# Attention kernel on 8 cores: a new order of the weight loads, and a first gate product taken in quarters of the contraction

### What does this kernel compute?

```python
xn = layernorm(x)                                   # x: (4, 4096, 1024) f32, no gamma or beta
q, k, v = split(xn @ W_qkv)                         # 16 heads of 64
q, k = layernorm(q) * gamma + beta, layernorm(k) * gamma + beta   # per head
attn = softmax(einsum('bqhd,bkhd->bhqk', q * SCALE, k))           # in windows of 64 tokens
s = (attn @ v) @ W_proj + b_proj
g = silu(xn @ sign(W_ffn).T)
return x + s * g
```

### What was edited?

The constants are loaded by ScalarE's own queue, with a small Exp behind them. Pieces and x tiles are loaded in another order: a gate piece, two x tiles, more gate pieces, then q, then k; ten staging buffers for the first 24 pieces (bprojf is one more) and five for the rest. The first gate product (`f0`) of tiles 0 to 3 is split into four parts `f0_0` to `f0_3`, of two matmuls each, and a part waits only for its own piece of weights. The scaling `wm` goes from GpSimd to ScalarE. For the last tile the second projection half is split into two of 256 columns (p2, p3), bias times gate (`bg`) is added to x ahead of the projection (`bx`), and the gate is multiplied in PSUM (`pg`). negM, S16 and r16 get four buffers for two, and all orders are new.

```diff
-NS = NOWN + 6
+NLATE = NOWN + 2
+NS = NLATE + 5
+N1 = 24
 RS = 6
 QK = ('q0', 'q1', 'k0', 'k1')
-DENSE = QK + ('v0', 'v1', 'f0', 'f1', 'p0', 'p1')
+DENSE = QK + ('v0', 'v1', 'f0', 'f1', 'p0', 'p1', 'p2', 'p3')
+COLS = {'0': slice(0, 512), '1': slice(512, 1024), '2': slice(512, 768), '3': slice(768, 1024)}
...
-xnT.0 xnT.1 xnT.2 f0.1 f0.2 xnT.3 f0.0 f0.3 q0.1 q0.0 q0.3 v0.2 v0.1 v0.0 q0.2 v0.3 q1.1 q1.2 q1.0 q1.3 f1.1 f1.3 qT.0
...
-p0.12 k1.14 sc.13 q0.14 k0.14 k0.15 q0.15 av.13 k1.15 q1.15 v0.14 p0.11 sc.14 v1.14 v0.15 v1.15 sc.15 f0.15 p0.13
-PT.15 av.14 f0.14 av.15 p1.13 aT.15 f1.14 p1.14 p0.14 p0.15 p1.15 f1.15
...
+xnT.0 f0_0.0 xnT.1 xnT.2 f0_1.0 xnT.3 f0_2.0 f0_3.0 f0_0.2 f0_1.2 f0_2.2 f0_0.1 f0_0.3 f0_3.2 f0_1.1 f0_2.1 f1.3 f1.0
+f0_1.3 f0_2.3 f0_3.3 f0_3.1 f1.1 q0.1 q0.3 q0.2 f1.2 q1.3 q1.1 q1.0 q1.2 q0.0 qT.1 k0.0 qT.3 k0.3 qT.2 v1.2 k0.1 k1.0
+qT.0 k1.2 k1.1 v0.2 k0.2 kT.0 k1.3 sc.0 v0.0 kT.1 v1.1 kT.3 xnT.4 v1.0 sc.1 kT.2 v0.3 q1.4 av.0 k1.4 v0.1 sc.3 k0.4
...
+p0.12 f1.14 f0.14 f0.13 sc.14 p1.12 q1.15 q0.15 av.13 k1.15 v1.14 v0.14 p0.13 p1.13 v1.15 av.14 v0.15 sc.15 f0.15
+f1.15 PT.15 p1.14 av.15 p0.14 aT.15 p0.15 p2.15 p3.15
...
-sg.0 sg.2 sg.3 lnx.1 rsx.1 lnx.2 rsx.2 sg.1 lnx.0 rsx.0 xnTe.0 xnTe.1 xnTe.2 lnx.3 rsx.3 si0.1 si0.2 xnTe.3 si0.0
...
+sg.5 lnx.0 rsx.0 sg.0 lnx.1 rsx.1 xnTe.0 sg.4 sg.3 xnTe.1 lnx.2 rsx.2 sg.1 lnx.3 rsx.3 sg.2 xnTe.2 sg.6 xnTe.3 si0.0
+wm.2 sg.7 si0.2 wm.3 si1.3 wm.1 si1.0 wm.0 si0.3 si0.1 wm.7 wm.4 si1.1 sq0.1 wm.5 wm.6 sq0.3 lq0.1 sq0.2 eq0.1 lq0.3
+wm.8 eq0.3 wm.11 si1.2 lq0.2 sq1.3 eq0.2 wm.14 wm.10 sq1.1 wm.9 lq1.3 eq1.3 lq1.1 eq1.1 sq1.0 sq1.2 wm.12 lq1.0 eq1.0
...
-bn.0 agg.0 bn.1 agg.1 bn.2 agg.2 xn.1 wr.3 xn.0 wr.0 xn.2 bn.3 agg.3 wr.2 xn.3 wr.1 wr.7 rq0.1 wr.4 mq0.1 rq0.3 rq0.0
...
-aE0.15 aE1.15 sb1.13 sb1.14 sb0.14 sb0.15 gm0.15 ga0.15 sb1.15 gm1.15 ga1.15
...
+bn.0 agg.0 bn.1 xn.0 agg.1 xn.1 bn.2 agg.2 bn.3 xn.2 agg.3 xn.3 wr.2 wr.3 wr.1 wr.0 wr.7 wr.4 wr.5 wr.6 rq0.1 wr.8
+rq0.3 wr.11 rq0.2 mq0.1 mq0.3 wr.14 wr.10 wr.9 mq0.2 rq1.3 rq1.1 mq1.3 mq1.1 wr.12 rq1.0 rq1.2 wr.13 mq1.0 mq1.2 qTe.1
...
+aE1.13 rq0.15 mq1.15 rk1.15 mq0.15 mk1.15 sb0.13 qTe.15 sb1.13 kTv.15 aE0.14 aE1.14 mx1.15 mx0.15 sm1.15 sm0.15 rcp.15
+bg0.15 bx0.15 sb1.14 aE1.15 aE0.15 bg1.15 sb0.14 bx1.15 pg0.15 ga0.15 pg2.15 pg3.15 ga2.15 ga3.15
...
-gs.0 wm.3 ws.3 dv0.1 wm.0 ws.0 wm.2 ws.2 wm.1 ws.1 wm.7 ws.7 wm.4 ws.4 wm.6 ws.6 wm.5 ws.5 wm.8 ws.8 wm.10 ws.10 wm.9
-ws.9 wm.11 ws.11 wm.12 ws.12 wm.15 ws.15 dv1.15 dp1.4 dp0.108 wm.14 ws.14 wm.13 ws.13 gm1.0 ga1.0 gm0.0 ga0.0 gm0.1
...
+gs.0 ws.2 ws.3 ws.1 ws.0 ws.7 ws.4 ws.5 ws.6 dv1.15 ws.11 ws.8 ws.14 ws.10 ws.9 dv0.14 ws.12 dp1.15 dp0.12 ws.13 ws.15
+gm1.0 ga1.0 gm0.0 ga0.0 gm0.1 ga0.1 gm1.1 ga1.1 gm0.3 ga0.3 gm1.2 ga1.2 gm0.2 ga0.2 gm1.3 ga1.3 gm1.4 ga1.4 gm0.4
...
-x.0 stf.0 stf.2 stf.3 x.1 x.2 stq.3 stf.1 c.0 stq.0 x.3 stq.2 stq.1 stq.7 stq.4 stf.4 stq.6 stq.5 stf.7 stq.8 stq.10
-stq.9 stf.6 stf.5 stq.11 c.1 stq.12 stq.15 stq.14 stq.13 x.4 x.5 dv.1 dP.1 dx.5 dv.0 dP.0 dv.2 da.0 dq.4 dP.2 dv.3
...
+stf.5 x.0 x.1 stf.0 stf.4 stf.3 x.2 x.3 stf.1 stf.2 stf.6 stq.2 stf.7 stq.3 stq.1 stq.0 stq.7 stq.4 stq.5 stq.6 stq.8
+stq.11 stq.14 stq.10 stq.9 stq.12 stq.13 stq.15 c.1 x.4 x.5 dP.0 dv.0 dP.1 dv.2 da.0 dx.5 dv.1 dk.4 dP.2 dv.3 dP.3
...
-dv.14 y.11 dv.15 da.14 y.13 ya.15 y.14 yb.15
...
+dv.14 da.14 dv.15 y.13 y.14 ya.15 yc.15 yd.15
...
-    groups = [k for k in pe if k[0] in DENSE]
+    stores = [k for k in sp if k[0] in ('y', 'ya', 'yc', 'yd')]
+
+    groups = [(n[:2], t) for n, t in pe if n[:2] in DENSE and n[2:] in ('', '_0')]
...
-    slot_st = {k: i % NS for i, k in enumerate(pieces)}
-    prev_st = {k: pieces[i - NS] for i, k in enumerate(pieces) if i >= NS}
-    fill_st = {k: i // NS + 1 for i, k in enumerate(pieces)}
+    slot_st = {k: i % NS if i < N1 else (i - N1) % NLATE for i, k in enumerate(pieces)}
+    prev_st, fill_st, last_st = {}, {}, {}
+    for k in pieces:
+        s = slot_st[k]
+        if s in last_st:
+            prev_st[k] = last_st[s]
+        fill_st[k] = fill_st[prev_st[k]] + 1 if k in prev_st else 1
+        last_st[s] = k
+
+    SLOT = {n: NOWN + i for i, n in enumerate(('b', 's', 'kT', 'E', 'PT', 'a', 'at'))}
...
-        stage += [b[:, 0:2 * D].bitcast(F32) for b in (kT_all, *pairs.values())]
+        stage += [bprojf[:, :]]
+        stage += [b[:, 0:2 * D].bitcast(F32) for b in
+                  (pairs['s_bf'], kT_all, pairs['E_sb'], pairs['PT_sb'], pairs['a_sb'], pairs['at_sb'])]
...
+        def wait_consumed(engine, k):
+
+            if k[0] == 'stf':
+                engine.wait_ge(done_s, CS[('sg', k[1])])
+            else:
+                engine.wait_ge(done_g, CG[('ws', k[1])])
+
+        def wait_unstaged(engine, name, t):
+
+            if t < 2 and SLOT[name] in last_st:
+                wait_consumed(engine, last_st[SLOT[name]])
...
-                elif t == 0:
-                    sync.dma_start(out=cst[:, :], in_=cst_d).then_inc(cst_loaded, 16)
-                    sync.dma_start(out=eye[:, :], in_=eye_d).then_inc(eye_loaded, 16)
-                    sync.dma_start(out=gb4[:, :], in_=gb4_d).then_inc(gb_loaded, 16)
-                else:
+                else:
+                    wait_unstaged(sync, 'b', 0)
                     sync.dma_start(out=bprojf[:, :], in_=bproj_d).then_inc(b_loaded, 16)
...
-                    gpsimd.wait_ge(done_g, CG[('wm', t)])
+                    if ('wm', t) in CG:
+                        gpsimd.wait_ge(done_g, CG[('wm', t)])
+                    else:
+                        gpsimd.wait_ge(done_s, CS[('wm', t)])
...
-            def e_gm(t, h):
-                c = slice(h * 512, (h + 1) * 512)
-                vector.wait_ge(done_v, CV[(f'sb{h}', t)])
+            def e_bg(t, h):
+                for k in normed[-2:]:
+                    vector.wait_ge(done_v, CV[('r' + k[0], k[1])])
+                wait_once(vector, b_loaded)
                 vector.wait_ge(done_s, CS[(f'si{h}', t)])
-                return vector.tensor_tensor(out=s_bf[t % 2][:, c], in0=s_bf[t % 2][:, c], in1=g_sb[t % NG][:, c], op=ALU.mult)
+                c = COLS[str(h)]
+                return vector.tensor_tensor(out=sq_sb[h][:, :], in0=g_sb[t % NG][:, c], in1=bprojf[:, c], op=ALU.mult)
+
+            def e_bx(t, h):
+                vector.wait_ge(done_v, CV[(f'bg{h}', t)])
+                vector.wait_ge(done_v, CV[('xn', t)])
+                c = COLS[str(h)]
+                return vector.tensor_tensor(out=x_sb[t % NX][:, c], in0=sq_sb[h][:, :], in1=x_sb[t % NX][:, c], op=ALU.add)
+
+            def e_pg(t, h):
+                c = COLS[str(h)]
+                b = P_A[bank_a[(f'p{h}', t)]][:, 0:c.stop - c.start]
+                vector.wait_ge(done_t, CT[(f'p{h}', t)])
+                vector.wait_ge(done_s, CS[('si' + '0111'[h], t)])
+                return vector.tensor_tensor(out=b, in0=b, in1=g_sb[t % NG][:, c], op=ALU.mult)
 
             def e_ga(t, h):
-                c = slice(h * 512, (h + 1) * 512)
-                vector.wait_ge(done_v, CV[(f'gm{h}', t)])
-                return vector.tensor_tensor(out=x_sb[t % NX][:, c], in0=s_bf[t % 2][:, c], in1=x_sb[t % NX][:, c], op=ALU.add)
+                c = COLS[str(h)]
+                vector.wait_ge(done_v, CV[(f'pg{h}', t)])
+                vector.wait_ge(done_v, CV[('bx' + '0111'[h], t)])
+                return vector.tensor_tensor(out=x_sb[t % NX][:, c], in0=P_A[bank_a[(f'p{h}', t)]][:, 0:c.stop - c.start],
+                                            in1=x_sb[t % NX][:, c], op=ALU.add)
...
+            scalar.dma_start(out=cst[:, :], in_=cst_d).then_inc(cst_loaded, 16)
+            scalar.dma_start(out=eye[:, :], in_=eye_d).then_inc(eye_loaded, 16)
+            scalar.dma_start(out=gb4[:, :], in_=gb4_d).then_inc(gb_loaded, 16)
+
+            wait_once(scalar, cst_loaded)
+            scalar.activation(out=unused[:, :], in_=cst[:, 0:1], func=AF.Exp, bias=cst[:, 1:2])
...
+            def e_wm(p):
+                scalar.wait_ge(done_v, CV[('wr', p)])
+                return scalar.mul(out=wmean[:, p, :], in_=wmean[:, p, :], mul=1.0 / HD)
...
-            def weights(n):
-
-                if n in started:
+            def weights(n, part):
+
+                if n in started or (n, part) in started:
                     return
-                started.add(n)
-                h = int(n[1])
+                started.add((n, part) if part else n)
+                h = int('0111'[int(n[1])])
+                own = [int(part)] if part else range(4)
                 if n in QK:
-                    own = [QK.index(n) * 4 + j for j in range(4)]
-                    tensor.wait_ge(done_g, max(CG[('ws', p)] for p in own))
+                    tensor.wait_ge(done_g, max(CG[('ws', QK.index(n) * 4 + j)] for j in own))
                 elif n[0] == 'f':
-                    tensor.wait_ge(done_s, max(CS[('sg', 4 * h + j)] for j in range(4)))
+                    tensor.wait_ge(done_s, max(CS[('sg', 4 * h + j)] for j in own))
...
```

(83 more changed lines are left out.)

64 lines of the change are left out of this document (32 added, 32 removed).

### What did one profiled run look like?

The page is one execution under the profiler, slowest core; times in us unless marked ns, Lnnn a source line. Parts: engine busy times, 40 slices in busy tenths (PEclk is TensorE's granted clock), DMA queues, the critical chain, the costliest instruction groups (busy, mean ns, idle before and its releaser), DMA issues.

```text
span 339.8 us, 7806 instructions; the slowest of 8 cores (335.9 to 339.8 us)
## 1 busy us (share of the span) xinstructions
PE 304.0 (89%) x2424; PEld 141.3 (42%) x2424; DVE 238.4 (70%) x384; ACT 194.6 (57%) x371; POOL 107.8 (32%) x101
## 2 busy tenths in 40 slices
PE   0049989989999999999999999999999989999994
...
POOL 0056365770000843329100505050503210502252
...
DMA  7999999089848579867893875567766474176433
GB/s 206 297 329 234 306 325 340 10 154 154 157 72 128 131 126 187 185 141 172 249 172 64 112 177 115 157 123 147 150 171 119 116 85 84 36 156 90 131 92 124
DMA packets 80600, 53.76 MB, mean 158 GB/s; under 512 B 70576, under 2 KB 72624, under 8 KB 80048
## 3 DMA queue, kind: packets, MB, share of 16 engines
...
...
## 4 chain that ended last, share of the span: by engine, by line
PE 77%; DMA 6%; issue 4%; ACT 4%; DVE 4%; SPq 2%; POOL 1%; ACTq 0%; DVEq 0%; POOLq 0%
PE P_A L682 72%; DMA cst_sb<-cst 4%; PE P_C L738 2%; PE P_C L707 2%; DMA xnT<-xnbf 2%; DMA qT_sb<-qkn 1%; DVE xnbf L401 1%; DVE qkn L418 1%; PE P_T L644 1%; POOL wqkv_sb L365 1%; SPq L293 1%; ACT sq_sb L533 1%; ACT L539 1%; PE P_T L691 1%; DVE wmean_sb L479 1%
## 5 line engine op out<-in xcount | busy, mean ns | idle before, releaser
L682 PE MATMUL P_A<-wqkv_sb,xnT 128*128 128x512 bf16 x768 | 175.3, 382 | 5.3 <-DMA xnT<-xnbf 2.0
L682 PEld LDWEIGHTS P_A<-wqkv_sb,xnT 128*128 128x128 bf16 x768 | 73.2, 98 | 92.6 <-issue 9.9
L374 POOL TENSOR_TENSOR s_bf<-s_bf,g_sb 128x512 bf16<-128x512 bf16 x30 | 35.7, 1191 | 185.2 <-DVE s_bf L473 158.2
L407 DVE TENSOR_REDUCE sumsq<-sq_sb 128x8 f32<-128x512 f32 x64 | 43.4, 680 | 43.3 <-ACT sq_sb L533 37.8
L682 PE MATMUL P_A<-wfs_sb,xnT 128*128 128x512 bf16 x256 | 59.4, 381 | 1.1 <-DVE qkn L418 1.1
L682 PE MATMUL P_A<-wproj_sb,at_sb 128*128 128x512 bf16 x256 | 58.2, 379 | 0.0
L533 ACT ACTIVATE sq_sb<-P_A 128x512 f32<-128x512 f32 x64 | 37.8, 592 | 30.5 <-PE P_A L682 28.9
L418 DVE TENSOR_TENSOR qkn<-P_A,rstd 128x512 bf16<-128x512 f32 x64 | 43.4, 681 | 5.3 <-ACT rstd L545 5.1
L682 PEld LDWEIGHTS P_A<-wproj_sb,at_sb 128*128 128x128 bf16 x256 | 24.9, 98 | 29.9
L682 PEld LDWEIGHTS P_A<-wfs_sb,xnT 128*128 128x128 bf16 x256 | 24.2, 98 | 29.6 <-issue 2.4
L380 POOL TENSOR_TENSOR x_sb<-s_bf,x_sb 128x512 f32<-128x512 bf16 x30 | 35.2, 1174 | 3.7
...
## 6 DMA issues: line engine op xcount, KB each, us to landing
...
```

What stands on the lines that cost most here:

```text
L374: ins = gpsimd.tensor_tensor(out=s_bf[t % 2][:, c], in0=s_bf[t % 2][:, c], in1=g_sb[t % NG][:, c], op=ALU.mult)
L407: return vector.tensor_reduce(out=sumsq[t % RS][:, i * 8:(i + 1) * 8], in_=sq_sb[slot_sq[(g, t)]][:, :].rearrange("p (h d) -> p h d", d=64 ...
L682: ins = tensor.matmul(out=P_A[bank_a[(n, t)]][:, :], lhsT=src[:, k * 128:(k + 1) * 128], rhs=w[:, k * 512:(k + 1) * 512], start=(k == 0), ...
```

### What were the times without the change?

| what | value |
|---|---|
| time, median of 3 runs | 342.82 us (342.45 to 342.98) |
| the profiled execution, its time and its span | 342.89 us, 339.8 us |
| PE busy in the span | 304.0 us (89%) |
| DVE, ACT, POOL busy | 238.4, 194.6, 107.8 us |
| chain that ended last, by engine | PE 77%; DMA 6%; issue 4%; ACT 4%; DVE 4% |

### What was predicted before the run?

TensorE was taken to bound the kernel, busy 304.0 of 339.8 us. From 342.8 us, 11 off for the earlier start, 3.5 lost again, 1 off at the end: 334.3; predicted 334.0, range 329.5 to 339.5 us.

### Faster or slower?

The kernel now needs 2.5% more time.

The change made the kernel slower: 350.57 us median of 4 runs (350.33 to 352.31) against 342.90 us for the kernel before, ratio 1.0252, 95% interval 1.021 to 1.0293. (Ratios and intervals here are those on record; they are not quotients of the medians, which would be 1.0224.) The profiled execution took 350.79 us, its span 349.2 us, on core 2; TensorE was busy for 306.8 us of it (88%).

A forecast was written before the change was run, and what follows sets the result against it.

The forecast's parts named there:

- some 9 us of small gaps: TensorE's idle time between its first transpose and last matmul, outside the 21.6 us before and about 5 us behind.
- The strongest way to the other side: Before 80 us, TensorE starved for q and k weights loses all the earlier start; new orders add gaps: 345 us; slower 0.04.
- The start waits for a constant, not for data: At the start, x lands at 4.67 us, but the first logarithm waits for cst until 17.60, first transpose at 21.55.
- The first quarter product starts near 12 us: At the start, x lands about 6.7 us, 5 us of steps follow; first part of the gate product near 12, not 24.6.
- TensorE loses 3 to 4 us of the shift again: After the start, work comes at the rate of weights, costing TensorE 3 to 4 us of the 10 to 12 gained.
- The date of the last piece of k: GpSimd's q and k pieces at about 1.95 us each, 31 us from about 27, so k1 complete only near 59 us.
- The end gains about 1 us: Behind the last matmul, Silu (0.69 us) and half of the last multiply and add leave the path: about 1 us.

### Why was the prediction wrong?

The forecast was 334.0 us, faster by 8.8 us; the kernel became slower by 7.7 us.

**The main cause** is a wait in the middle that the forecast had not seen: the load of x tile 4 stands in the load queue behind the bias, whose buffer has become one of the ten staging buffers and is in use until GpSimd has finished the last piece of k (65.86 us). The tile is issued at 66.3 us, shares the DMA engines with the projection weights (two loads of 1024 KB as bf16, twice that as f32), lands at 84.8 us, and stops VectorE's list for 9.1 us; TensorE then waits 8.3 us for a k that VectorE would have finished, and runs at the lower clock for some 5 us after. With nothing but x tiles 4 and 5 moved ahead of the bias the kernel took 340.65 us instead of 350.57, and TensorE's busy time from 82 to 98 us rose from 7.66 to 16.00 us. With the queue left as it was and only an eighth of the projection weights loaded, it took 340.57 us: the tile then landed 7.2 us after its issue, early enough. (The kernel before took 343.22 us beside these two runs.)

Point by point:

- *TensorE bounds the kernel, so the change can act only at the two ends and on some 9 us of small gaps.* This is the step that failed: the new order of the loads made a gap of 8.3 us in the middle, where the forecast had put nothing. A list that fixes the order of a queue can make a new gap anywhere. The diff told of it: bprojf becomes a staging buffer, its load gets a new wait (`wait_unstaged`), and x.4 and x.5 follow it in the list.
- *The strongest way to the other side is that GpSimd, VectorE and the loads starve TensorE for the q and k weights and the new orders add gaps, 345 us.* Half of it came about: the new orders did add a gap. TensorE was not starved for weights: with only the x tiles moved the kernel is faster than before, though GpSimd works at the same pace (1.90 us a piece, as before, now without the 0.25 us of scaling).
- *The start waits for a constant, not for data.* The constant was one of several waits that end at almost the same time. With the constants alone on a queue of their own, the first transpose stayed between 22.0 and 23.9 us over the cores and the time at 341.93 us (ratio 0.9985, 0.9956 to 1.0014). Before the change the constant let the first logarithm go at 17.3 to 20.0 us over the cores; with it out of the way, the sign of a gate piece, which ScalarE's list has ahead of the logarithm of tile 0, began at 18.3 to 20.5 us, and the normalisation of tile 0 then took 1.00 to 2.17 us instead of 0.81, beside GpSimd. The whole change moved the first transpose to 11.8 to 15.5 us; the new order without the constants' own queue was not run, so it is not shown whether the constants were needed for that.
- *The first quarter product starts near 12 us, a shift of 10 to 12 us.* Too large: it started at 14.9 to 17.8 us over the cores, 8.0 to 11.2 us earlier than the first gate product of the same core before. The x tile, second in its queue, was taken for landed at 6.7 us and landed at 7.2 to 10.8 us. From there to the first product it took 6.4 to 7.8 us, not 5: VectorE's list has the statistics of x tile 1 ahead of the normalisation of tile 0, which in the slowest core began at 14.47 us, 1.3 us after its factor was ready.
- *TensorE loses 3 to 4 us of the shift again while weights come in.* With the x tiles moved this is about right up to 82 us: in the slowest core the first transpose came 8.4 us earlier (13.19 us), and TensorE had done 59.91 - 55.08 = 4.8 us more work at 82 us. But 2.4 us more are lost between 98 and 160 us in that core (58.91 us busy against 61.27), which the forecast had put at nothing. The size of this second loss differs by core: busy time from 98 to 160 us was 58.9 to 61.6 us over the eight cores, against 60.3 to 61.3 before. Gaps at transposes by DMA are part of it: the largest single wait there is 1.9 us, for PT. The date of the last piece of k was too early as well, 59 us where it came at 65.9: GpSimd's first piece waited until 31.2 us for its scaling, which ScalarE ran 1.9 us after the sum was there, behind a table load and a Silu. With the main cause removed the kernel gains 0.7% (interval 0.4 to 1.0%), about 2.5 us, where 8.8 had been forecast.
- *The end gains about 1 us.* Right: 3.8 us instead of 4.9 from the last matmul to the end in the slowest cores.

The page "DMA: Bandwidth & Descriptors" of the Trainium skill, section "Issuing engines are not separate DMA queues", says that transfers of all issuing engines run on the same 16 DMA engines and interleave. These runs agree: the same x tile, from the same queue at the same time, took 18.5 us beside the full projection weights of GpSimd's queue and 7.2 us beside an eighth of them.

What share of the later gaps belongs to which transpose was not tried, nor whether the wait goes as well when only VectorE's list is changed, so that the k of TensorE stands ahead of the statistics of x tile 4.
